# K-means and cluster tables of a clustered attention: updates four tiles behind, reordered sums, a two-block table, and tables made one group later

### What is the reference?

```python
def _kmeans_l1(data, n_clusters, iters):          # data: 1024 x 16 bits, per head
    cent0 = data[init_idx]
    def step(_, cent):
        dist = jnp.sum(jnp.abs(data[:, None, :] - cent[None, :, :]), axis=-1)
        lab = jnp.argmin(dist, axis=1)
        oh = (lab[:, None] == jnp.arange(n_clusters)[None, :]).astype(data.dtype)
        cnt = oh.sum(0)
        new = oh.T @ data / jnp.maximum(cnt, 1)[:, None]
        return jnp.where((cnt > 0)[:, None], new, cent)
    cent = jax.lax.fori_loop(0, iters, step, cent0)
    dist = jnp.sum(jnp.abs(data[:, None, :] - cent[None, :, :]), axis=-1)
    return jnp.argmin(dist, axis=1)
...
centroids = jnp.einsum('bhsc,bhsd->bhcd', oh, q) / jnp.maximum(cnt, 1)[..., None]
cs = jax.nn.softmax(jnp.einsum('bhcd,bhkd->bhck', centroids, k) * scale, axis=-1)
top_vals, top_idx = jax.lax.top_k(cs, TOP)
mass = top_vals.sum(-1)
...
improved = base.at[bI, hI, sI, idx_tok].set(new_vals)
out = jnp.einsum('bhsk,bhkd->bhsd', improved, v)
```

### What does the change do?

In the clustering TensorE updates tile st-4 after the assignment of tile st, with four buffers of `steps` instead of two. It computes the second pair's sums first and signals each pair by itself. The table is laid out in two blocks of 48 rows, at partitions 0 and 64, each for two of the four heads of a quad; 32 matmuls with a selection of the identity's columns turn it, where 16 transposes did; what is placed is copied without a mask, into a `wt` that GpSimd sets to zero at the start. In the cluster tables the table of group g-1 is made after the maxima of group g, and the sums of exponentials have two buffers.

```diff
+PART_ROWS = PARTS * PATTERNS
+ROWS = 64 + PART_ROWS
+STEP_BUFFERS = 4
...
-                for g in range(QUADS):
-                    for p in range(2):
-                        for lane in range(LANES):
-                            out = (first_pair(st) if lane < 2 else second_pair(st))[:, cols]
-                            last = nc.tensor.matmul(out, ohp[...], wt[...], start=(lane % 2 == 0), stop=(lane % 2 == 1))
-                last.then_inc(s["pairs_ready"], 1)
+                for second, event in ((1, s["second_ready"]), (0, s["first_ready"])):
+                    for g in range(QUADS):
+                        for p in range(2):
+                            out = (second_pair(st) if second else first_pair(st))[:, cols]
+                            for lane in range(2 * second, 2 * second + 2):
+                                last = nc.tensor.matmul(out, ohp[...], wt[...], start=(lane % 2 == 0), stop=(lane % 2 == 1))
+                    last.then_inc(event, 1)
...
-                        last = nc.tensor.transpose(flat(turned_at(half)[:, b]), flat(parts[:, half * 8 + b]), m["identb"][:])
+                        for hh in range(2):
+                            last = nc.tensor.matmul(flat(turned_at(half, hh)[:, b]), flat(parts[:, half * 8 + b]),
+                                                    m["identb"][:].rearrange("p (i q c) -> p q i c", i=2, q=2)[:, hh], start=True, stop=True)
...
+                for st in range(TILES):
+                    assign(it, st)
+                    if st >= STEP_BUFFERS:
+                        update(it, st - STEP_BUFFERS)
+                for st in range(TILES - STEP_BUFFERS, TILES):
+                    update(it, st)
...
                 dve.wait_ge(s["second_copied"], n + 1)
+                dve.wait_ge(s["first_ready"], n + 1)
...
-                    dve.wait_ge(s["oh_ready"], n - 1)
+                    dve.wait_ge(s["oh_ready"], n + 1 - STEP_BUFFERS)
...
-                step(nc.vector.tensor_copy(mid[:, 0], whole.unsqueeze(2).broadcast_to(twice)))
-                step(nc.vector.tensor_tensor(rest, whole, mid[:, 0, :, 0], ALU.subtract))
-                step(nc.vector.tensor_copy(mid[:, 1], rest.unsqueeze(2).broadcast_to(twice)))
-                step(nc.vector.tensor_tensor(mid[:, 2], rest.unsqueeze(2).broadcast_to(twice), mid[:, 1], ALU.subtract), s["parts_ready"])
+                step(nc.vector.tensor_copy(parts[:, :, 0], lane_sum))
+                step(nc.vector.tensor_tensor(rest, lane_sum, parts[:, :, 0], ALU.subtract))
+                step(nc.vector.tensor_copy(parts[:, :, 1], rest))
+                step(nc.vector.tensor_tensor(parts[:, :, 2], rest, parts[:, :, 1], ALU.subtract), s["parts_ready"])
...
-                    last = nc.vector.tensor_scalar(wt[:, 8:16, hh::2, :], turned_at(1)[:, :, hh::2, 0:CLUSTERS], m["own"][:, hh:hh + 1], None, ALU.mult)
+                    last = nc.vector.tensor_copy(wt[64 * hh:64 * hh + PART_ROWS, 8:16, hh::2, :], turned_at(1, hh)[:, :, :, 0:CLUSTERS])
...
-                    last = nc.scalar.activation(wt[:, 0:8, hh::2, :], turned_at(0)[:, :, hh::2, 0:CLUSTERS], ACT.Copy, scale=m["own"][:, hh:hh + 1])
+                    last = nc.scalar.activation(wt[64 * hh:64 * hh + PART_ROWS, 0:8, hh::2, :], turned_at(0, hh)[:, :, :, 0:CLUSTERS], ACT.Copy)
...
+            nc.gpsimd.memset(wt[:], 0.0).then_inc(s["wt_zeroed"], 1)
...
-                if g >= 1:
-                    act.wait_ge(s["base_read"], g)
...
                 step(nc.vector.tensor_scalar(bias[:, g, :], src, ..., ALU.is_gt, ALU.mult), s["bias_ready"])
+                if g >= 1:
+                    table(g - 1)
                 dve.wait_ge(s["exp_ready"], g + 1)
                 dve.sem_inc(s["scores_read"], 1)
                 step(nc.vector.scalar_tensor_tensor(out=m["kept"][:], ...), s["kept_ready"])
-                step(nc.vector.reciprocal(m["rsum"][:, 0:1], m["esum"][:, 0:1]))
...
-                step(nc.vector.tensor_tensor(t3[:, g, 2], m["tbl_rest"][:], t3[:, g, 1], ALU.subtract))
+            table(QUADS - 1)
```

More of the change, by code:

```diff
@@ L33 @@
 PARTS = 3
-ROWS = PARTS * CPAD
+PART_ROWS = PARTS * PATTERNS
+ROWS = 64 + PART_ROWS
+STEP_BUFFERS = 4
 SELECT = QUADS * LANES * ROWS
@@ L102, in load_constants @@
 def load_constants(nc, m, dram):
-    plain = ["ident", "m16", "m4", "own", "thr", "outside", "restart",
+    plain = ["ident", "m16", "m4", "thr", "outside", "restart",
              "number", "same_expert", "earlier_chunk",
@@ L255, in kmeans @@
     x01, ohp, steps, oh, xsT = m["x01"], m["ohp"], m["steps"], m["oh"], m["xsT"]
-    both, wt, parts = m["both"], m["wt"], m["parts"]
+    both, wt = m["both"], m["wt"]
+    parts = flat(m["y"][:])[:, 512:896].bitcast(BF16).rearrange("p (b m a) -> p b m a", b=QUADS * LANES, m=PARTS)
     dist, second = (m[n][:, 0:2 * SC].rearrange("p (b c) -> p b c", b=2) for n in ("t1", "t2"))
@@ L268, in kmeans, with turned_at @@
     firsts = ps[:, 2048:2048 + QUADS * BITS]
-    def turned_at(half):
-        return ps[0:ROWS, 2560 + half * 512:3072 + half * 512].bitcast(BF16).rearrange("p (b i c) -> p b i c", b=8, i=QUADS)
-    with phase(nc, "km", "first_set first_turned pairs_ready second_copied dist_ready prefix_ready steps_ready oh_ready updated "
+    def turned_at(half, hh):
+        return ps[64 * hh:64 * hh + PART_ROWS, 2560 + half * 512:3072 + half * 512].rearrange("p (b i c) -> p b i c", b=8, i=2)
+    with phase(nc, "km", "first_set first_turned first_ready second_ready wt_zeroed second_copied dist_ready prefix_ready steps_ready oh_ready updated "
                          "cent_step tab_step spare_ready parts_ready turned wt_act wt_dve queries_out keys_out zeroed") as (block, s):
@@ L287, in assign @@
                     pe.wait_ge(s["wt_dve"], it + 1)
+                    if isinstance(it, int) and it == 0:
+                        pe.wait_ge(s["wt_zeroed"], 1)
                 if not (isinstance(it, int) and it == 0 and st < 2):
                     pe.wait_ge(s["dist_ready"], it * TILES + st - 1)
-                for g in range(QUADS):
-                    for p in range(2):
-                        cols = slice((QUADS * g + 2 * p) * CLUSTERS, (QUADS * g + 2 * p + 2) * CLUSTERS)
-                        for lane in range(LANES):
-                            out = (first_pair(st) if lane < 2 else second_pair(st))[:, cols]
-                            last = nc.tensor.matmul(out, ohp[:, (2 * g + p) * LANES + lane, st * P:(st + 1) * P], wt[:, g * LANES + lane, 2 * p:2 * p + 2, :],
-                                                    start=(lane % 2 == 0), stop=(lane % 2 == 1))
-                last.then_inc(s["pairs_ready"], 1)
+                for second, event in ((1, s["second_ready"]), (0, s["first_ready"])):
+                    for g in range(QUADS):
+                        for p in range(2):
+                            cols = slice((QUADS * g + 2 * p) * CLUSTERS, (QUADS * g + 2 * p + 2) * CLUSTERS)
+                            out = (second_pair(st) if second else first_pair(st))[:, cols]
+                            for lane in range(2 * second, 2 * second + 2):
+                                last = nc.tensor.matmul(out, ohp[:, (2 * g + p) * LANES + lane, st * P:(st + 1) * P], wt[:, g * LANES + lane, 2 * p:2 * p + 2, :],
+                                                        start=(lane % 2 == 0), stop=(lane % 2 == 1))
+                    last.then_inc(event, 1)
             def update(it, st):
@@ L320, in _, with iteration @@
             turn(1)
[L321 to L326, removed]
+            def iteration(it):
+                for st in range(TILES):
[4 more added lines that the diff above has]
+                    update(it, st)
+            iteration(0)
             with nc.tensor.Fori(0, KM_ITERS - 1) as it:
                 turn(it + 2)
[L329 to L334, removed]
+                iteration(it + 1)
             turn(KM_ITERS + 1)
@@ L350, in step_function @@
                 dve.wait_ge(s["prefix_ready"], n + 1)
-                if not (isinstance(it, int) and it == 0 and st < 2):
-                    dve.wait_ge(s["oh_ready"], n - 1)
-                nc.vector.tensor_tensor(steps[:, st % 2, :, 1:CLUSTERS + 1], pm[:, st % 2], pm[:, st % 2, :, CLUSTERS - 1:CLUSTERS].broadcast_to([P, HEADS, CLUSTERS]),
+                if not (isinstance(it, int) and it == 0 and st < STEP_BUFFERS):
+                    dve.wait_ge(s["oh_ready"], n + 1 - STEP_BUFFERS)
+                nc.vector.tensor_tensor(steps[:, st % STEP_BUFFERS, :, 1:CLUSTERS + 1], pm[:, st % 2], pm[:, st % 2, :, CLUSTERS - 1:CLUSTERS].broadcast_to([P, HEADS, CLUSTERS]),
                                         ALU.is_equal).then_inc(s["steps_ready"], 1)
@@ L401, in table @@
                                              two[:, 1].rearrange("p g l a -> p (g l) a").unsqueeze(2).broadcast_to([P, QUADS * LANES, 4, 4]), ALU.add))
-                whole, mid = lane_sum, parts[:].rearrange("p b m a c -> p m b a c")
```

(52 more changed lines are left out.)

### Where does the old version spend its time?

How to read it: one execution, slowest core, us unless ns; L and a number is a source line. 1 busy time by engine, 2 the same in 40 slices (tenths; PEclk the granted TensorE clock), 3 DMA queues, 4 the chain that set the end, 5 groups by cost and what they waited for, 6 DMA issues and landing times. The chain is left out here.

```text
span 4963.1 us, 74392 instructions
## 1 busy us (share of the span) xinstructions
PE 3368.3 (68%) x29632; PEld 1696.6 (34%) x29636; DVE 3049.4 (61%) x4545; ACT 1596.2 (32%) x2860; POOL 491.4 (10%) x356
## 2 busy tenths in 40 slices
PE   4455696445597545498544488178877978887797
PEld 2443223444223444223444223142342234224223
DVE  6766674776684766684766675437525823752582
ACT  2111273111173211164211155015521731452273
POOL 0331000332000233000233000000000000000000
PEclk7555697555597555598655589588986988898798
DMA  1000100000100000010000010101001000100100
GB/s 42 0 0 13 30 27 31 1 0 11 32 27 5 26 0 0 30 37 8 26 0 0 17 39 14 34 11 45 10 5 45 20 4 7 48 10 5 45 20 5
DMA packets 68832, 90.92 MB, mean 18 GB/s; under 512 B 16592, under 2 KB 50000, under 8 KB 68112
## 3 DMA queue, kind: packets, MB, share of 16 engines
q1 hardware_dynamic: 68624, 88.07, 5.5%
HBM read 52.08 MB, written 35.65 MB: 18 GB/s over the span
## 5 line engine op out<-in xcount | busy, mean ns | idle before, releaser
L737 DVE TENSOR_REDUCE neg<-ps 128x1 bf16<-128x1024 f32 x1024 | 1210.4, 1219 | 297.6 <-PE ps L673 297.6
L456 POOL TENSOR_TENSOR oh<-steps 128x400 bf16<-128x400 bf16 x352 | 491.2, 1395 | 2252.9 <-DVE steps L353 2252.9
L723 ACT ACTIVATE probs_again<-ps 128x512 f32<-128x512 f32 x1024 | 530.5, 603 | 435.9 <-PE ps L685 435.4
L723 ACT ACTIVATE probs<-ps 128x512 f32<-128x512 f32 x1024 | 530.2, 603 | 358.1 <-PE ps L685 357.6
L295 PE MATMUL ps<-wt,ohp 96*128 96x50 bf16 x11264 | 519.4, 218 | 52.9 <-DVE wt L412 42.3
L295 PEld LDWEIGHTS ps<-wt,ohp 96*128 96x128 bf16 x11264 | 484.8, 119 | 70.6 <-issue 46.0
L673 PE MATMUL ps<-ka,qa_again 72*128 72x512 bf16 x1024 | 345.9, 423 | 112.0 <-DMA ka<-k_rows 99.9
L673 PE MATMUL ps<-ka,qa 97*128 97x512 bf16 x1024 | 344.5, 422 | 66.8 <-DMA ka<-bias_rows 54.7
L444 ACT ACTIVATE t<-ps 128x400 f32<-128x400 f32 x352 | 177.2, 503 | 651.9 <-PE ps L295 651.9
L362 DVE TENSOR_TENSOR_SCAN yT<-restart,t 128x400 f32<-128x400 f32 x352 | 345.6, 982 | 1.5
L346 DVE TENSOR_TENSOR t<-ps,t 128x400 f32<-128x400 f32 x352 | 199.2, 566 | 228.3 <-ACT t L444 226.7
(11 more groups left out here) (283 smaller groups left out, 3627.5 us busy)
## 6 DMA issues: line engine op xcount, KB each, us to landing
k_rows<-k_parts SPq DMA_DIRECT2D x24, 768.0 KB, 5.5
ka<-k_rows SPq DMA_DIRECT2D x96, 192.0 KB
qa<-q_rows SPq DMA_DIRECT2D x96, 96.0 KB
qa_again<-q_rows SPq DMA_DIRECT2D x96, 96.0 KB
q_rows<-q_parts SPq DMA_DIRECT2D x8, 768.0 KB, 3.3
oht_rows<-oht SPq DMA_DIRECT2D x4, 1024.0 KB, 3.8
bias_rows<-bias SPq DMA_DIRECT2D x16, 256.0 KB, 2.3
qa<-oht_rows SPq DMA_DIRECT2D x32, 100.0 KB
```

The costliest lines, as they stand in the source:

```text
L456: nc.gpsimd.tensor_tensor(oh[:, st, :, 0:CLUSTERS], steps[:, st % 2, :, 1:CLUSTERS + 1], steps[:, st % 2, :, 0:CLUSTERS], ALU.subtract).th ...
L723: nc.scalar.activation(probs[:, step % 2, i, :], chunk_at(n), ACT.Exp, scale=SCALE).then_inc(s["exp_ready"], 1)
L737: nc.vector.tensor_reduce(neg[:, sub % 2, j:j + 1], unit_at(u), AX.X, ALU.max, negate=True).then_inc(s["units_read"], 1)
```

### How long did it take before?

| what | value |
|---|---|
| time, median of 3 (lowest to highest) | 4966.93 us (4963.4 to 4967.73) |
| profiled execution: own time, span | 4965.16 us, 4963.1 us |
| busy in the span: PE, PEld, DVE, ACT, POOL | 3368.3, 1696.6, 3049.4, 1596.2, 491.4 us |
| granted TensorE clock, mean | 0.725 |
| DVE distance (L346), 352 times | 566 ns each, 228.3 us idle before, 226.7 of it for ACT's copy |
| DVE scan (L362), comparison (L353), 352 times each | 982 ns, 648 ns |
| POOL one-hots (L456), 352 times | 1395 ns each |
| a tile's 32 assignment matmuls (L295), in the timeline | 1.52 us |
| a pass's 16 transposes of the table (L312), in the timeline | 1.94 us |
| placing a half of the table: ACT (L440), DVE (L412), two each | 1.08 us, 0.77 us |
| attention matmuls L673, L685, L695, busy | 690.4, 627.4, 550.8 us |
| one score matmul (L673): mean of the span, mean in 100 to 620 us | 422 to 423 ns, 493 ns |

### What happened to the run time?

New time over old: 0.9449, so faster.

The kernel after took 4692.9 us (median of 4 runs, 4677.49 to 4706.89) against 4967.1 us before (4 runs, 4963.4 to 4967.73): ratio 0.9449, 95% interval 0.9414 to 0.9483, about 274 us less. The four runs of after lie 29 us apart, those of before 4 us. The granted clock goes with them: 0.764 and 0.766 in the two slower ones, 0.771 in both faster ones.

What follows compares the result with a forecast made beforehand. The prediction took DVE to pace the clustering, held back once in every two tiles. Clustering 157 us plus cluster tables 84 us made 241 us, so 4967 - 241 = 4726 us, range 4695 to 4770.

Steps and rivals of the forecast that it cites:

- Stream of tiles: Clustering: updates four tiles behind bring ordinary passes to the update-free pass's 13.74 us, 3.04 us in each of 40, 122 us.
- Second sums first: Clustering, pass start: ScalarE copies during the other half of the matmuls, about 0.5 us sooner, 44 x 0.5 = 22 us.
- Table parts: Clustering: three operations writing the table's parts write 256 instead of 512 elements; with two casts 0.55 us less, 24 us.
- Placing: Clustering: placing reads fp32 from PSUM, an estimated 0.25 us more on DVE in each pass, minus 11 us.
- The turn: Clustering: turning the table has twice the matmuls of half the columns, so no change.
- Cluster tables: Next group's maxima start at once; the table sticks out by about 1.1 to 1.3 us; 21 us a batch, 84 us.
- the likeliest case: Whole kernel: most likely 4726 us, from 157 us saved in clustering plus 84 us in the cluster tables.
- The way to slower: Attention: denser stages leave TensorE a lower granted clock, costing up to 316 us, about 5040 us; slower 0.02.

### Why was the prediction right for the stream of tiles and wrong at the turn?

**The main cause.** Most of the gain is in the clustering: 337.6 to 292.2 us in each of four batches, 182 us in all. Of that 40 x 3.04 = 122 us come from the stream of tiles: with the updates four tiles behind, the next tile's matmuls no longer stand behind an update that waits for GpSimd's one-hot, and a pass takes from its first scan to its last 13.74 us instead of 16.78. Another 40 x 1.50 = 60 us come from the gaps between passes. The cluster tables gave 21.3 us a batch, as VectorE (DVE) no longer waits for TensorE's matmuls with a group's values before it takes the next group's maxima (0.15 us between, where there were 8.23), and took back 1.3 us at their end, 80 us in all. Together 262 us, and the profiled spans differ by 263.8 us. The timed medians differ by 274 us; the 10 us on top are of the size of the spread of the runs after, and stay unattributed.

**Stream of tiles: right.** The forecast read the new pace from a pass that had no updates in its way, 13.74 us from the first scan to the last against 16.78 us, and took 3.04 us off each of 40 passes. All passes after measure 13.73 to 13.74 us. This worked because the old kernel already held a stretch that ran as the new one would, with the same limit behind it.

**Second sums first: right.** The forecast let ScalarE copy the second pair while TensorE makes the first. From the first matmul of a pass to DVE's first distance it was 2.08 us and is 1.61 us, 0.47 us against the forecast 0.5.

**Table parts: right.** The forecast took 0.55 us off the operations that split the table. With 256 elements written instead of 512 the casts went from 0.43 to 0.29 us each and the last subtraction from 0.69 to 0.43 us: 0.54 us against 0.55.

**Placing: too small a charge.** The forecast added 0.25 us for copying the turned table into `wt`. Two copies of 48x400 from fp32 in PSUM take DVE 1.16 us where two masked ones of 96x400 from bf16 took 0.77: 0.39 us more, not 0.25. Over 40 passes that is 6 us in the other direction.

**The turn: the step that failed.** The forecast said that twice the matmuls of half the columns make no change. It counted columns as if each matmul had the array for itself. The turn of the table by TensorE took 1.05 instead of 1.94 us: 0.89 us in each of 40 gaps, 36 us, the largest error of the sum. At a granted clock of 0.50 (1.2 GHz) the trace has two matmuls of 64 columns start within 7 ns of each other and the next two 53 ns later, where one transpose of 128 columns started every 107 ns: two matmuls whose outputs lie in different partition blocks ran side by side. The Trainium skill says this in TensorEngine Tiling (Array Packing), section Tiling Modes: tiles work independently, and different ones "can execute LdWeights and Matmul in parallel". Its table under Theoretical Speedup allows up to twice the rate where the free dimension of the weights is at most 64; here it is 48, and 1.94 to 1.05 us is 1.85 times. The trace agrees, though no run here took the alternation of blocks away.

**The bookkeeping of a pass.** 0.54 + 0.89 - 0.39 + 0.47 = 1.51 us is what the gap between two passes should have lost; it lost 1.50 (15.62 to 14.12). The forecast had 0.80 and put it on 44 passes. The first pass of the run has its first scan only 0.17 us earlier: its table, turn and first matmuls gain as well, but the work ahead of them now ends 1.3 us later, with 0.75 instead of 0.41 us for clearing `steps`, which has four buffers now. So 40 is the better number. In the profile the clustering gave 182 us where 157 were forecast: 122 for the stream as forecast, 60 for the gaps instead of 35.

**Cluster tables: right, a little high.** The forecast had the next group's maxima start at once and the delayed table stick out of a short wait. Forecast 84 us, measured 80: the maxima of the next group start 0.15 us after the product instead of 8.23, and a table sticks out of its new gap by 1.46 us where 1.1 to 1.3 were expected.

**The range.** It held the profiled execution (4701.23 us) but not the median. Its lower end allowed 31 us under the likeliest case. The missed turn alone is worth 36 us; with it the sum would have been 4690 us. That this is within 3 us of the median is partly luck, as 10 us of the timed gain have no cause here. The runs after spread over 29 us where those of before had spread over 4, which three times of the old kernel could not show.

**The way to slower** was a lower clock in the attention; its score matmuls have the same mean as before (422 and 424 ns against 422 and 423), so it did not occur.

### What carries over to other kernels?

Look in the old trace for a stretch that lacks what the change takes away, here a last pass without updates: its pace, and what limits it, is the best forecast of the new pace. When a layout change moves matmul outputs to other partitions, don't price them by their columns alone: outputs in separate partition blocks with few weight columns can overlap, and the starts of such matmuls elsewhere in the old kernel show it beforehand: in the updates four matmuls of 17 columns, into four blocks, start within 27 ns. The busy time of a short run of matmuls hides it, as it holds the whole length of the last one. Work put into another engine's waiting time costs what it sticks out, once for each time that it is put there, the last one included.

### What did the runs show of the hardware?

The stream of tiles is now paced by DVE, which goes from distance to comparison to scan without a pause; GpSimd has 0.51 us to spare in each tile, but the two slow each other. The subtraction on GpSimd takes 1.47 us beside DVE's scan, and 0.86 us in all 44 passes for the last tile, with DVE idle. DVE's comparison takes 0.57 us in the first tile, with GpSimd idle, and the next scan starts 1.86 us after the one before. From then on a comparison starts while GpSimd works and takes 0.69 us (the last of a pass 1.04), and the scans stand 1.98 us apart: 0.12 us of each tile is the price of GpSimd's work. Such a comparison ends 0.42 to 0.43 us after GpSimd does, in all of its 308 cases: below at 209.39 against 208.96, and, with a later end of GpSimd, at 219.28 against 218.86. That is what one would see if the comparison did not begin its work before GpSimd ended. The scan keeps its 0.98 to 0.99 us with or without GpSimd (timeline of after).

```profile
204.87 0.57 DVE L360 TENSOR_TENSOR steps<-yT 128x400 bf16<-128x400 f32 x1
...
207.49 1.47 POOL L465 TENSOR_TENSOR oh<-steps 128x400 bf16<-128x400 bf16 x1 [0.51 <-DVE steps L360]
...
208.70 0.69 DVE L360 TENSOR_TENSOR steps<-yT 128x400 bf16<-128x400 f32 x1
...
217.39 1.47 POOL L465 TENSOR_TENSOR oh<-steps 128x400 bf16<-128x400 bf16 x1 [0.51 <-DVE steps L360]
218.24 1.04 DVE L360 TENSOR_TENSOR steps<-yT 128x400 bf16<-128x400 f32 x1
...
219.37 0.86 POOL L465 TENSOR_TENSOR oh<-steps 128x400 bf16<-128x400 bf16 x1 [0.51 <-DVE steps L360]
```

The Trainium skill names a reason in GPSIMD Engine Reference, section Specifications: GpSimd's SBUF interfaces are shared with VectorE, with contention where a DVE instruction has two SBUF inputs, as the scan and the comparison have. The durations agree with that for GpSimd and for the comparison; no run here took one of the two engines' inputs away.

Short matmuls gain less from the higher clock than their columns say. In the trace of after, assignment matmuls of 50 columns start 42 ns apart where the granted clock is 0.50 and 25 ns apart where it is 1.00. The updates, four matmuls to four blocks, start 27 and 25 ns apart as groups at the same two levels.
